# Attention: stacks of the second branch sent at other times, one ScalarE copy per chunk instead of two, maxima 32 jobs ahead instead of 31

**Profile.** The page is one execution under the profiler, slowest core; times in us unless marked ns, Lnnn a source line. Parts: engine busy times, 40 slices in busy tenths (PEclk is TensorE's granted clock), DMA queues, the critical chain, the costliest instruction groups (busy, mean ns, idle before and its releaser), DMA issues. The chain is left out here.

```text
span 701.9 us, 10021 instructions; the slowest of 8 cores (692.3 to 701.9 us)
## 1 busy us (share of the span) xinstructions
PE 637.6 (91%) x3602; PEld 360.2 (51%) x3602; DVE 495.9 (71%) x649; ACT 388.2 (55%) x733; POOL 212.8 (30%) x244
## 2 busy tenths in 40 slices
PE   5799999999969899999999999888796899999995
PEld 2556333343423333333333333377685788788884
DVE  5156888887758797998979887285966666755444
ACT  3001887877747687887868878564643232222221
POOL 9992100100178521000000000173763532243220
PEclk9655999999989999999999999998889999999998
DMA  8973221000055654000000000191002121213210
GB/s 207 160 114 68 40 32 24 1 1 1 1 134 97 107 79 69 2 1 1 2 1 1 1 2 1 52 316 69 1 1 67 56 60 46 63 52 100 62 44 30
DMA packets 39896, 38.00 MB, mean 54 GB/s; under 512 B 24342, under 2 KB 28456, under 8 KB 39816
## 3 DMA queue, kind: packets, MB, share of 16 engines
q1 hardware_dynamic: 35688, 28.17, 16.7%
q0 software_dynamic: 3824, 8.80, 7.3%
q10 hardware_dynamic: 336, 0.40, 0.4%
HBM read 23.51 MB, written 1.11 MB: 35 GB/s over the span
## 5 line engine op out<-in xcount | busy, mean ns | idle before, releaser
L564 DVE TENSOR_REDUCE max_part<-p_pair 128x1 f32<-128x1024 f32 x256 | 305.1, 1220 | 77.1 <-PE p_pair L313 75.8
L541 ACT ACTIVATE prob<-p_score 128x512 f32<-128x512 f32 x512 | 270.9, 603 | 99.0 <-PE p_score L329 98.7
L313 PE MATMUL p_pair<-k_rows,q_rows 63*128 63x512 f32 x512 | 206.6, 479 | 16.4 <-DMA q_rows<-q_rows 7.7
L329 PE MATMUL p_score<-q_rows,k_rows 64*128 64x512 f32 x512 | 206.2, 460 | 1.6 <-ACT prob L541 1.6
L313 PEld LDWEIGHTS p_pair<-k_rows,q_rows 63*128 63x128 f32 x512 | 88.0, 194 | 185.6 <-ACT prob L541 132.3
L345 PE MATMUL p_av<-prob,v_ones 128*32 128x512 f32 x1024 | 137.3, 607 | 2.4 <-ACT prob L541 0.7
L329 PEld LDWEIGHTS p_score<-q_rows,k_rows 64*128 64x128 f32 x512 | 89.4, 186 | 14.8 <-ACT prob L541 11.5
L1326 DVE TENSOR_TENSOR act_lo<-gated,act_hi 128x512 fp32r<-128x512 f32 x52 | 54.0, 1041 | 60.8 <-ACT act_hi L1215 60.5
L1230 ACT ACTIVATE gated<-p_unit 128x512 f32<-128x512 f32 x36 | 21.6, 599 | 105.0 <-PE p_unit L1023 86.5
L1599 POOL TENSOR_TENSOR gated<-gated,cw_all 128x512 f32<-128x512 f32 x32 | 42.5, 1330 | 85.1 <-ACT gated L1230 77.9
L1021 PE MATMUL p_unit<-h_feat,w_experts_high 128*128 128x512 f32 x144 | 58.3, 405 | 5.4 <-DVE gated L1318 5.3
(11 more groups left out here) (181 smaller groups left out, 750.0 us busy)
## 6 DMA issues: line engine op xcount, KB each, us to landing
cw_all<-cw_kept SPq DMA_DIRECT2D x32, 256.0 KB, 3.2
w_raw<-in_experts SPq DMA_DIRECT2D x18, 384.0 KB, 12.5
k_rows<-k_part SPq DMA_DIRECT2D x96, 64.0 KB, 2.5
q_rows<-y_feat POOLq DMA_DIRECT2D x90, 64.0 KB, 3.6
q_rows<-max_neg SPq DMA_DIRECT2D x128, 0.5 KB, 2.1
ff_raw<-in_ff POOLq DMA_DIRECT2D x8, 256.0 KB, 3.7
x_feat<-in_x_feat SPq DMA_DIRECT2D x4, 256.0 KB, 7.2
x_in<-in_x_own SPq DMA_DIRECT2D x2, 512.0 KB, 5.8
```

What stands on the lines that cost most here:

```text
L313: done = nc.tensor.matmul(banks[:, kc, :], qs[row:row + MAX_ROW, h, q0:q0 + T], ks[row:row + MAX_ROW, h, kc * C:(kc + 1) * C], start=True, ...
L329: nc.tensor.matmul(bank[:, :], ks[row:row + SIDE, h, key:key + T], qs[row:row + SIDE, h, c * C:(c + 1) * C], start=True, stop=True).then_i ...
L541: nc.scalar.activation(prob[k // QUAD % 2][:, k % QUAD, :], bank[:, :], ACT.Exp, scale=1.0 / DK ** 0.5).then_inc(act_read, 1)
L564: nc.vector.reduce_max(mpart[n % 2][:, t, half:half + 1], pair, AX.X).then_inc(dve_read, 1)
```

**Old kernel.**

| | before |
|---|---|
| time, median of 3 runs | 709.22 us (702.43 to 713.66) |
| profiled execution: its time, its span | 703.68 us, 701.9 us |
| slowest and fastest core of it | 701.9 and 692.3 us |
| PE (TensorE) busy | 637.6 us, 91% |
| DVE (VectorE) busy | 495.9 us, 71% |
| ACT (ScalarE) busy | 388.2 us, 55% |
| POOL (GpSimd) busy | 212.8 us, 30% |
| DVE L564, reduction of a pair | x256, mean 1220 ns |
| ACT L541, exponential | x512, mean 603 ns |
| PE L313, maxima | x512, mean 479 ns |
| PE from 140 to 180 us | busy 38.55 of 40 us, granted clock 1.00 |
| PE from 200 to 215 us | busy 9.66 of 15 us, granted clock 0.77 |

**Task.**

```python
def mha(xin, wq, bq, wk, bk, wv, bv, wo, bo):            # H = 8 heads of DK = 16
    q = (xin @ wq.T + bq).reshape(b, s, H, DK)
    k = (xin @ wk.T + bk).reshape(b, s, H, DK)
    v = (xin @ wv.T + bv).reshape(b, s, H, DK)
    scores = jnp.einsum('bshd,bthd->bhst', q, k) * (1.0 / np.sqrt(DK))
    a = jax.nn.softmax(scores, axis=-1)                  # subtracts each row's maximum
    return jnp.einsum('bhst,bthd->bshd', a, v).reshape(b, s, DH) @ wo.T + bo

xh = x[:, :, :128]                                       # x: 4 x 2048 x 256
x1 = layernorm(xh + mha(xh, ...first branch...))
xsh = holt(x, 0.1, 0.1)[:, :, :128]                      # exponential smoothing along the sequence
x2 = layernorm(xsh + mha(xsh, ...second branch...))
y = concatenate([x1, x2])
# then relu feed-forward, layer norms, a mixture of 16 routed experts and a shared one, a layer norm
```

**Change tried.**

`LEAD` becomes 32, and the side jobs of TensorE and VectorE (sums, transposes, values, output projections) move by one to three steps. SyncE sends the second branch's key stacks of head h in the round of unit 12 + h, where it was 10 + h. In the second branch ScalarE copies each projected chunk once, into `qk_f`; the high part is now a GpSimd copy of that, and the low part waits for it. The wait for the stacks stands in GpSimd's program instead of ScalarE's. The second branch's query stacks are issued one head at a time between the pieces of the feed-forward weights, not behind all eight pieces.

```diff
@@ -33,7 +33,7 @@
 KEYS = S // HALVES
 HALF_TILES = NT // HALVES
 MAX_JOBS = TC * NCH
-LEAD = 2 * MAX_JOBS - 1
+LEAD = 2 * MAX_JOBS
 WEIGH_LAG = 3
 
 
@@ -70,17 +70,17 @@
     at = {}
     for n in range(BATCH, UNITS_A, BATCH):
         branch, c, h = unit_of(n - 1)
-        at[n, 5], at[n, 6] = ("o_sum", n // BATCH - 1), ("o_tok", n // BATCH - 1)
+        at[n, 5], at[n, 7] = ("o_sum", n // BATCH - 1), ("o_tok", n // BATCH - 1)
         if h == H - 1:
-            at[n, 9], at[n, 10] = ("o_feat", branch, c), ("project", branch, c)
+            at[n, 10], at[n, 13] = ("o_feat", branch, c), ("project", branch, c)
     for i in range(OCH):
         at[i, 9] = ("turn", i)
     for i in range(QK_CHUNKS):
         at[5 + i, 1] = ("qk", 1, i)
     for i in range(NT // V_TILES):
-        at[0, 2 * i] = ("v", 0, i * V_TILES)
-        at[6 + 3 * i, 12] = ("v", 1, i * V_TILES)
-    at[UNITS_A - 1, 8] = ("y_turn",)
+        at[0, 2 * i + 1] = ("v", 0, i * V_TILES)
+        at[6 + 3 * i, 13] = ("v", 1, i * V_TILES)
+    at[UNITS_A - 1, 9] = ("y_turn",)
 
     def block(m, into):
         if m < total:
@@ -250,12 +250,12 @@
                 load_rows(n)
                 if n + 3 < H:
                     first_keys(n + 3)
-                h = n - OCH * H + H - 2
+                h = n - OCH * H + BATCH
                 if 0 <= h < H:
 
                     sp.wait_ge(parts_ready, 2 * QK_CHUNKS)
 
-                    sp.wait_ge(act_full, ACT_AT["score", step_of(n - 2, NT - 1)] + 1)
+                    sp.wait_ge(act_full, ACT_AT["score", step_of(OCH * H - H + h, NT - 1)] + 1)
                     for half in (1, 0):
                         stack_keys(sp, h, half)
             for i in range(2):
@@ -465,23 +465,14 @@
                 act.wait_ge(act_full, ACT_AT[job] + 1)
                 return p_act[ACT_AT[job] % SCORES]
 
-            def high_qk(bank, branch, i):
-
-                x, c = QK_ORDER[i]
-                bias = bqk[:, branch, "qk".index(x):"qk".index(x) + 1]
-                return bias, nc.scalar.activation(part_of[x][0][:, c * C:(c + 1) * C], bank[:, :], ACT.Identity, bias=bias)
+            bias_of = lambda branch, x: bqk[:, branch, "qk".index(x):"qk".index(x) + 1]
 
             def take_qk(branch, i):
-                if i == 0:
-
-                    for h in range(H):
-                        wait_stacked(act, h, branch)
-                else:
+                if i:
 
                     act.wait_ge(parts_ready, branch * QK_CHUNKS + i)
-                bank = full(("qk", branch, i))
-                bias, _ = high_qk(bank, branch, i)
-                nc.scalar.activation(qk_f[:, :], bank[:, :], ACT.Identity, bias=bias).then_inc(act_read, 1)
+                nc.scalar.activation(qk_f[:, :], full(("qk", branch, i))[:, :], ACT.Identity,
+                                     bias=bias_of(branch, QK_ORDER[i][0])).then_inc(act_read, 1)
 
             def take_sums(b):
                 if b:
@@ -520,8 +511,11 @@
             act.wait_ge(bias_loaded, 16)
             for i in range(QK_CHUNKS):
 
+                x, c = QK_ORDER[i]
+
                 act.wait_ge(qk_made, i + 1)
-                high_qk(p_act[i % SCORES], 0, i)[1].then_inc(hi_made, 1)
+                nc.scalar.activation(part_of[x][0][:, c * C:(c + 1) * C], p_act[i % SCORES][:, :], ACT.Identity,
+                                     bias=bias_of(0, x)).then_inc(hi_made, 1)
 
             act.wait_ge(pads_set, HALVES)
             act.wait_ge(parts_ready, 4)
@@ -692,7 +686,15 @@
                 x, c = QK_ORDER[i]
                 cols = slice(c * C, (c + 1) * C)
 
+                if i == 0:
+
+                    for h in range(H):
+                        wait_stacked(pool, h, 1)
+
                 pool.wait_ge(act_read, ACT_AT["qk", 1, i] + 1)
+                nc.gpsimd.tensor_copy(part_of[x][0][:, cols], qk_f[:, :]).then_inc(hi_made, 1)
+
+                pool.wait_ge(hi_made, QK_CHUNKS + i + 1)
                 nc.gpsimd.tensor_tensor(part_of[x][1][:, cols], qk_f[:, :], part_of[x][0][:, cols].bitcast(F32), ALU.subtract
                                         ).then_inc(parts_ready, 1)
 
@@ -743,6 +745,9 @@
                 load_ff(k)
             for k, (_, dst, at) in enumerate(ff_pieces):
 
+                pool.wait_ge(act_full, ACT_AT["score", step_of(OCH * H - H + k, NT - 1)] + 1)
+                stack_queries(pool, k, later_queries[k])
+
                 cols = slice(at, at + FF_STAGE)
 
                 pool.wait_ge(ff_loaded[k % 2], 16 * (k // 2 + 1))
@@ -755,11 +760,6 @@
 
                     pool.wait_ge(ff_lo, k + 1)
                     load_ff(k + 2)
-
-            for h in range(H):
-
-                pool.wait_ge(act_full, ACT_AT["score", step_of(OCH * H - H + h, NT - 1)] + 1)
-                stack_queries(pool, h, later_queries[h])
 
             pool.wait_ge(power_set, 1)
             pool.wait_ge(z_var_ready, 1)
```

**After the run.** New time over old: 1.0949, so slower.

The changed kernel takes 769.51 us (median of 4 runs, 766.92 to 788.08), the kernel before 705.83 us beside it (701.82 to 713.66): a ratio of 1.0949, 95% interval 1.0836 to 1.1062. The profiled execution took 770.56 us. In some executions of either kernel the cores of one die have a lower granted clock and take longer; the ratios leave these out.

What follows compares the result with a forecast made beforehand. The prediction took TensorE to bound the attention stage and summed 709 + 70 (longer turns) - 8 (stall gone) - 10 (side jobs filling idle time) = 761 us, range 732 to 782, with 0.85 for slower by over 2%.

Steps and rivals of the forecast that it cites:

- the split pair: Attention stage: 32 jobs ahead puts the weighing group between a pair's two maxima matmuls; turn 2.62 to 3.2 us, plus 70 us.
- The hold: Attention stage, split pair's PSUM bank: held 3.2 us from first matmul until TensorE is released, so no turn can be shorter.
- The release: Last part of the bank's hold in the attention stage: some 0.1 us after VectorE's reduction to release TensorE.
- 120 turns of 0.58 us more: Attention stage: thirty of the 32 units carry maxima, 120 turns, each 0.58 us longer: plus 70 us.
- The side jobs: Attention stage: TensorE's sums, transposes and values partly fill the new idle time, about 10 us off.
- The step that failed: Attention stage: key stacks no longer stand in SyncE's queue ahead of the row loads, so the 7.7 us stall goes.
- The forecast of 8: Attention stage: gain from removing the stall behind the key stacks, 7.7 us, entered in the sum as 8.
- the expert stage behind it unchanged: Expert stage, after the attention stage: the change adds and removes nothing there.
- The fear that half-microsecond gaps would cost clock: Attention stage: gaps each turn could lower the granted clock from 1.00; no separate size, the reason for the range's high end.
- The other side: Attention stage: overlap hides the hold, turn stays 2.62 us; 701 us, or 695 if run-in gains; no separate chance given.

**Why the prediction was right, and one of its steps wrong.**

**The cause is the split pair.** The changed kernel is 9.5% slower (769.51 against 705.83 us) because with the maxima 32 jobs ahead, where it was 31, the weighing group stands between the two matmuls of one pair of maxima. The pair's PSUM bank is held for the matmul, the group, the second matmul and the reduction; TensorE wants it again one turn later, and waits. The turn of four steps goes from 2.62 to 3.32 us. Two settings, the lead and the step of the weighing group, crossed, show that it is neither of them alone (median times; behind "before" the kernel before in the same session):

| | group after the third step | group after the fourth step |
|---|---|---|
| 31 jobs ahead | 691.41 us (rest of the change in; before: 701.33) | 772.79 us (before: 708.50) |
| 32 jobs ahead | 763.48 us alone, 769.51 in the whole change | 686.96 us (rest of the change in; before: 701.33) |

A turn takes 2.61 or 2.62 us on one diagonal, where pairs are whole, and 3.32 or 3.33 on the other, where one is split. The fast kernel with 32 has the new steps of the side jobs and the slow one with 31 the old ones, so these aren't the cause either. With 30 jobs ahead, again split, it took 769.18 us: the slowdown doesn't follow the distance.

**The hold, term by term.** Forecast: 1.43 us from the first matmul of the pair to the second, 0.5 until VectorE starts, 1.18 for the reduction, 0.1 until TensorE goes on, 3.2 in all. The trace after has 1.42 (147.60 to 149.02), 0.53 (to 149.55), 1.18 (half of 2.35) and 0.19 (to 150.92). The release was mis-sized by half. Forecast were 120 turns of 0.58 us more, +70. Set beside the kernel that has all of the change but the new lead and side steps, the changed one has 91 turns without a side job on core 0, 0.68 us longer each (3.33 against 2.66), 61.5 us in all; at that price the 118 turns that carry maxima would be 80 us.

**The side jobs** were put at 10 us of this idle time. The 27 turns that hold one (over 2.8 us long with the old lead) grew by only 8.7 us together, where 27 times 0.68 is 18.4: they fill about 10.

**The step that failed** is the one that put the whole stall of 7.7 us down to the key stacks in SyncE's queue, and sized it by the wait alone. On the profiled core 5.3 of these us stood behind the key stacks; two waits of 1.2 us came later, in and behind a burst of query stacks from GpSimd. With the key stacks alone sent later, TensorE still waited 4.1 us for a row load, in such a burst of 36 transfers issued in one go, and the attention stage gained 5 us. With the query stacks spread out as well, the old lead kept, it gained 12 (last attention output of the median core at 446.2 us before, 434.6 then). That is more than the wait, for the granted clock fell behind the stall: on the profiled core of the kernel before, TensorE stood still for 5.34 us until 206.10, and from 206 to 210 us its clock was 0.50, the 1.2 GHz level; the turn in it took 3.9 us, where it is 2.7 without the stall. In the changed kernel both kinds of stack are moved and the stall is gone. What this is worth there is less than 12 us: with the new lead and side steps alone the last output came at 510.3 us, in the whole change at 505.6, so 4.7 us. The forecast of 8 lies between the two sizes, and that is luck.

**The sum.** The attention stage grew by 59 us (446.2 to 505.6), where 70 - 10 - 8 = 52 was forecast. From the turns it is 80 - 10 - 12 = 58: the cost of the longer turn was put 10 us too low and the gain of the stall 4 too low, and the two errors partly cancel.

**The remaining 4 us** of the 64 lie on the slowest cores. The median core's span grew by 60.7 us (696.3 to 757.0), about as much as the attention stage; the forecast had the expert stage behind it unchanged. But in the profiled run the two slowest cores, 0 and 1, have a granted clock of 0.86 and 0.84 in that stage (507 to 768 us) and the other six 0.93 to 0.96. That the change does this isn't shown. The fear that half-microsecond gaps would cost clock in the attention stage didn't come true: between 100 and 480 us it is 1.00, the 2.4 GHz level, with TensorE busy for 285.9 of the 380 us.

**The other side** was that overlap hides the longer hold, with 701 us. It didn't: while the maxima matmul (L313) waits for its pair, the score matmul of the same step (L329), which needs nothing of that pair, starts with it, at 147.60, and not ahead. The Trainium skill, page "TensorE: Matmul & The Clock Gate", section "The mechanism", says that matmuls start and end in program order, "strict FIFO, no reordering"; the starts in this trace agree (147.60 for both). The Trainium skill, page "PSUM — Partial Sum Buffer", section "PSUM bank collisions raise a hardware error", has TensorE and VectorE kept off the same bank at the same time; that is why the wait can't just be dropped, and no run here tried it.

**What to carry to other kernels.**

In a software pipeline with two buffers, write down for each buffer the time from its first write to its release, and all that stands between in the writer's order; if that is more than the time after which the writer wants the buffer again, here one turn, it sets the turn. Changing a lead by one shifts a pair against everything else in the loop: check the parity, not only the distance. With the group moved behind the whole pair, lead 32 and the rest of the change took 686.96 us against 701.33 for the kernel before, so the same diff with one more line would have been a gain of 2.1% (1.7 to 2.4).

A stall costs more than its wait when the clock falls behind it. Compare turn by turn with a run that hasn't the stall, and not by the wait alone.

**What was not expected of the hardware.**

- With only the key stacks out of SyncE's way, small transfers issued in the middle of a burst of 36 transfers of 64 KB from GpSimd's queue took long: the four row transfers of 0.5 KB from 221.45 us on needed 4.1 to 5.8 us from issue to landing, and those from 284 to 398 us in the same run, without a burst, 1.9 to 2.2. SyncE had itself issued six key transfers from 214.04 to 218.47 us, so the burst's share isn't separated.
- From the end of the reduction to the start of the matmul that waited for it there are 0.19 us (150.73 to 150.92), about twice what was estimated.
- TensorE with a gap of some 0.93 us in most turns kept a granted clock of 1.00 from 100 to 480 us, while one stall of 5.34 us in the kernel before was followed by 0.50 from 206 to 210 us.
